# A gated cross-attention and mixture-of-experts block: one GpSimd operation, one PSUM bank and one TensorE product change places

### What does this kernel compute?

```python
def layernorm(x):                                   # over the last axis
    return (x - mean(x)) / sqrt(var(x) + 1e-5)

def xattn(q, k, v):                                 # k = v = context, 8 groups of 32 channels
    t, p, g = Wt @ v, Wp @ q, Wg @ k                # [256, 1024] per batch
    att = sum over a group of p * g
    y = Wz (block diagonal by group) @ (att * t)
    mu, var = mean and variance of y over its group
    return (y - mu) * rsqrt(var + 1e-5) * gn_w + gn_b + v

def ffn(x):                                         # x: [2048, 1024]
    top = softmax(x @ W_router.T), the 2 largest of 8, renormalised
    h = (x @ A_expert.T) * top                      # rank 16 each
    return x @ W_base.T + b_base + 2 * (h @ B_expert.T)

x = x + tanh(g_xattn) * xattn(layernorm(x), ctx, ctx)
x = x + tanh(g_ffn) * ffn(layernorm(x))
```

### What was edited?

Three moves, with no work added or removed. GpSimd takes the group rstd of batch 0 ahead of the low half of weight chunk 0 and no longer behind its first five slices. The row sums of the context of batch 2 go into the upper half of bank 5 and no longer into bank 3, so TensorE waits only for the banks of tile 0 of batch 0 before them; as bank 5 also holds a gram tile of batch 2, `center_s` of batch 2 waits until both tiles have been scaled. TensorE takes the last y product of batch 1 ahead of its weighted S.

```diff
--- before.py
+++ after.py
@@ -350,9 +350,9 @@
 
         def c_row_bank(b):
 
-            if early(b):
-                return bank[4 if b else 2][:, C:2 * C]
-            return bank[3 if is_batch(b, 2) else 2][:, 0:C]
+            if is_batch(b, 0, 1, 2):
+                return bank[(2, 4, 5)[b]][:, C:2 * C]
+            return bank[2][:, 0:C]
 
         def v_bank(b, m):
 
@@ -518,10 +518,9 @@
             pool.wait_ge(wm_hi, 1)
             nc.gpsimd.tensor_tensor(w_m[1][:, :, :], w_m_full[:, :, :], w_m[0][:, :, :].bitcast(F32),
                                     ALU.subtract).then_inc(wm_ready, 1)
+            rstd_group(0)
             half_low(0, 0)
-            half_low(0, 1, 1)
-            rstd_group(0)
-            half_low(0, 1, KH - 1, 1)
+            half_low(0, 1)
             half_low(1, 0, 2)
             rstd_x(1)
             half_low(1, 0, 2, 2)
@@ -853,7 +852,7 @@
             def center_s(b, t):
 
                 dve.wait_ge(c_row_done, count(1, b, 1))
-                dve.wait_ge(s_scaled_ready, count(T, b, t + 1))
+                dve.wait_ge(s_scaled_ready, count(T, b, T if is_batch(b, 2) else t + 1))
                 dve.wait_ge(x_shift_ready, count(T, b, t + 1))
                 to = sn_early[:, t, :] if early(b) else s_bank(b, t)
                 nc.vector.scalar_tensor_tensor(to, c_row_bank(b), x_shift[:, t:t + 1], s_scaled[:, t, :],
@@ -1396,8 +1395,9 @@
             first_chunk(0, 0)
             pe.wait_ge(s_scaled_ready, count(T, 1, T))
             first_chunk(0, 1)
+            pe.wait_ge(sn_ready, count(T, 1, T))
+            early_y(1, 3)
             early_weighted(1)
-            early_y(1, 3)
 
             def next_gram(b):
                 pe.wait_ge(banks_read, banks_read_by(b - 2, 0))
@@ -1434,7 +1434,7 @@
             rest(0, 0, True)
             rest(0, 1, True)
             first_chunk(1, 0)
-            pe.wait_ge(banks_read, banks_read_by(0, 1))
+            pe.wait_ge(banks_read, banks_read_by(0, 0))
             ctx_rows(2)
             next_gram(2)
             transposes(1, (2, 3))
```

### What did one profiled run look like?

The page is one execution under the profiler, slowest core; times in us unless marked ns, Lnnn a source line. Parts: engine busy times, 40 slices in busy tenths (PEclk is TensorE's granted clock), DMA queues, the critical chain, the costliest instruction groups (busy, mean ns, idle before and its releaser), DMA issues.

```text
span 383.0 us, 6246 instructions
## 1 busy us (share of the span) xinstructions
PE 365.7 (95%) x2146; PEld 346.3 (90%) x2146; DVE 241.7 (63%) x722; ACT 169.9 (44%) x283; POOL 178.1 (46%) x114
## 2 busy tenths in 40 slices
PE   8995899976999999999999999999999999999996
PEld 8672789976999989999899999999899999999996
DVE  1384987896568775766767665767667664562501
ACT  1553758721483446352582346452582352043030
POOL 0129399237450786137640685236840583031511
PEclk9999799996999999999999999999999999999999
DMA  7999902211561364040822237031731301001102
GB/s 278 351 387 382 384 9 110 68 43 56 167 218 56 112 215 171 1 138 28 278 105 63 101 130 248 6 110 55 254 129 55 110 18 39 0 2 55 56 0 110
DMA packets 20866, 48.80 MB, mean 127 GB/s; under 512 B 2160, under 2 KB 6384, under 8 KB 20848
## 3 DMA queue, kind: packets, MB, share of 16 engines
q1 hardware_dynamic: 20528, 48.54, 35.6%
q10 hardware_dynamic: 320, 0.03, 0.1%
HBM read 40.18 MB, written 8.39 MB: 127 GB/s over the span
## 4 chain that ended last, share of the span: by engine, by line
PE 76%; DVE 6%; SPq 4%; DMA 4%; POOL 4%; issue 3%; ACT 2%; POOLq 0%; DVEq 0%; ACTq 0%
PE bank L1173 56%; PE bank L1183 8%; PE bank L1289 5%; PE bank L1259 3%; DMA w_ext_raw<-in_w_ext_t 3%; DVE x L933 1%; DVE x_stats L939 1%; POOL cd_lo L480 1%; PE bank L1220 1%; PE bank L1229 1%; DMA out<-fin 1%; DVE x_stats L808 1%; POOL fin L503 1%; POOL cs_lo L475 1%; ACT y L625 1%
## 5 line engine op out<-in xcount | busy, mean ns | idle before, releaser
L1173 PE MATMUL bank<-w_ext_hi,xt_hi 128*128 128x384 f32 (+1 forms) x384 | 131.9, 343 | 0.9 <-ACT y L620 0.7
L1173 PE MATMUL bank<-w_ext_lo,xt_hi 128*128 128x384 f32 (+1 forms) x384 | 129.3, 337 | 0.0
L1173 PE MATMUL bank<-w_ext_hi,xt_lo 128*128 128x384 f32 (+1 forms) x384 | 129.2, 336 | 0.0
L1173 PEld LDWEIGHTS bank<-w_ext_hi,xt_hi 128*128 128x128 f32 x384 | 72.4, 189 | 2.6 <-ACT y L620 1.5
L1173 PEld LDWEIGHTS bank<-w_ext_hi,xt_lo 128*128 128x128 f32 x384 | 72.2, 188 | 0.2
L1173 PEld LDWEIGHTS bank<-w_ext_lo,xt_hi 128*128 128x128 f32 x384 | 72.1, 188 | 0.0
L503 POOL TENSOR_TENSOR fin<-fin,resid 128x1024 f32<-128x1024 f32 x15 | 35.9, 2393 | 33.2 <-ACT fin L651 19.8
L651 ACT ACTIVATE fin<-bank,fin_shift,fin_scale 128x384 f32<-128x384 f32 (+1 forms) x45 | 25.3, 631 | 39.5 <-PE bank L1289 25.4
L480 POOL TENSOR_TENSOR cd_lo<-cd_raw,cd_hi 128x1024 fp32r<-128x1024 f32 x10 | 23.8, 2401 | 25.7 <-ACT cd_hi L595 25.6
L625 ACT ACTIVATE y<-x,x_neg_mean 128x1024 f32<-128x1024 f32 x16 | 18.4, 1152 | 36.0 <-DVE x_var L946 35.3
L497 POOL TENSOR_TENSOR resid<-x,tf_bias 128x1024 f32<-128x1024 f32 x14 | 33.3, 2395 | 0.5
(11 more groups left out here) (140 smaller groups left out, 698.4 us busy)
## 6 DMA issues: line engine op xcount, KB each, us to landing
out<-fin SPq DMA_DIRECT2D x15, 512.0 KB, 2.8
cd_raw<-in_ctx_cols SPq DMA_DIRECT2D x14, 512.0 KB, 7.1
xd_raw<-in_x_cols SPq DMA_DIRECT2D x14, 512.0 KB, 7.9
cs_raw<-in_ctx SPq DMA_DIRECT2D x14, 512.0 KB, 5.5
x_w<-in_x SPq DMA_DIRECT2D x14, 512.0 KB, 3.3
w_ext_raw<-in_w_ext_t SPq DMA_DIRECT2D x4, 768.0 KB, 13.7
w_ext_raw<-in_w_ext_t SPq DMA_DIRECT2D x2, 784.0 KB, 12.5
cd_first<-in_ctx_cols SPq DMA_DIRECT2D x4, 256.0 KB, 4.3
```

The lines of the kernel that those rows point to most:

```text
L1173: last = nc.tensor.matmul(dst, w_at(weights[a], k), m_at(moving[c], k), start=(k == 0 and (a, c) == PARTS[0]), stop=(k == steps - 1 and (a ...
```

### How fast was the old version?

| | before |
|---|---|
| median of 3 runs | 386.35 us (385.97 to 387.89) |
| the profiled execution | 384.83 us, span 383.0 us |
| TensorE matmul busy | 365.7 us (95%) |
| VectorE, ScalarE, GpSimd busy | 241.7, 169.9, 178.1 us |
| granted TensorE clock, mean | 0.982 |
| HBM read, written | 40.18 MB, 8.39 MB |

### What was predicted before the run?

The prediction took the kernel to be bound by TensorE almost everywhere, with two long stalls. Its terms were 5.6 + 7.1 - 0.5 = 12.2 us, so 386.35 - 12.2 = 374.1 us, range 371.3 to 378.5.

### Did it help?

The edit saved 3.3% of the run time.

The changed kernel takes 373.39 us (median of 4 runs, 372.98 to 374.41), the kernel before 386.16 us beside it (384.40 to 387.89). The ratio is 0.9674, with a 95% interval of 0.9625 to 0.9722: 12.6 us less of 386.16 us, between 10.7 and 14.5. The profiled execution took 373.39 us at a span of 371.6 us, 11.4 us under the span before.

The account below looks back on a forecast made before the run.

Parts of the forecast that it names:

- The first step: First TensorE stall, for batch 0's centred rows: GpSimd's rstd about 6 us sooner, gain held to 5.6 us by GpSimd's pace.
- The second step: Second TensorE stall, at batch 2's ctx sums: 8.0 us of idle time and clock, capped at 7.1 by VectorE's context half.
- The third step: At the weighted S: a new wait on VectorE takes 0.5 us off the gain.
- The fourth step: Reordered y product: removes a 0.7 us wait ahead of the point where GpSimd holds TensorE back, so nothing added.
- The way in which the time could have stayed the same: Loads, GpSimd's splitting and VectorE's batch 2 chain set pace; both stalls return later at lower clock: 386.5 us, chance 0.03.

### Why was the prediction right?

The forecast was 374.1 us, 12.2 us less than before, and 373.39 us were measured, 12.6 us less by the ratio (10.7 to 14.5). The main cause is the end of two stalls of TensorE, 5.58 us for batch 0's centred rows and 5.70 us for the emptying of two banks, together with the low clock that followed each, less what GpSimd and VectorE then make TensorE wait. In the traces that is 4.97 us up to batch 0's b_up product and 6.87 us from there to the y products of batch 2, 11.84 us in all; the other 284 us stayed the same.

The first step said that GpSimd could take the rstd 6 us sooner, and that its own pace, not TensorE's, would cap the gain at the b_up product: 5.6 us. The cap was right and the size 0.6 us too high; the 5.6 us were not added up from GpSimd's rows, they are the size of TensorE's idle time. With the rstd alone moved, the stretch from batch 0's group variance to that product shrank by 5.00 us (34.96 for 39.96), the product waited 1.0 us for GpSimd, and the time fell by 4.7 us by the medians. The forecast gave the b_up split 0.3 us of slack; by the rows it is 0.14 us (67.04 to the product's start at 67.18). TensorE's own sum would have been 5.58 us of idle time, about 1.75 us of clock (5.85 us from the transposes to the next feed-forward product before, 4.10 after without its wait) and 0.7 us for the y copy, 8.0 in all; against it stand 0.58, 0.51, 0.72 and 1.02 us of new waits, which leaves 5.2. The chain of waits of the changed kernel shows the cap: from 39.91 us on it runs through GpSimd's splitting, up to the b_up product.

```profile
38.45 1.39 ACT w_ext_hi L664
39.91 2.00 POOL w_ext_lo L509 x2
41.90 1.03 POOL x_rstd L469 x2
42.93 1.97 POOL w_ext_lo L509 x2
44.89 1.64 POOL x_rstd L490
46.53 12.31 POOL w_ext_lo L509 x11
...
59.15 1.00 POOL w_ext_lo L509
60.15 2.35 POOL b_up_lo L532
62.54 1.66 PE bank L1288 x9
```

The columns are start, us and what. Between ScalarE's copy of a weight half, which ends at 39.84, and TensorE's product at 62.54, GpSimd holds all but 0.4 us. This is how the first two slices of that chain begin before, and then after:

```profile
44.50 1.98 POOL L509 TENSOR_TENSOR w_ext_lo<-w_ext_raw,w_ext_hi 128x384 fp32r<-128x384 f32 x2 [6.45 <-ACT w_ext_hi L665]
```

```profile
39.91 2.00 POOL L509 TENSOR_TENSOR w_ext_lo<-w_ext_raw,w_ext_hi 128x384 fp32r<-128x384 f32 x2 [0.64 <-ACT w_ext_hi L664]
```

From there to the end of the b_up split it took GpSimd 22.54 us before and 22.58 after, and 22.54 to 22.56 in every other kernel that leaves the split on GpSimd. So GpSimd's own pace is this fixed length, and what the change moved is its start, by 4.92 us from the group variance (17.28 to 12.36). That start is a matter of ScalarE: it copies the weight half directly behind its copy of the second tile's centred rows, which hangs on the rstd. The slack of GpSimd's splitting was the 6.45 us, of which 0.64 are left.

The term that was mis-sized is GpSimd's rstd and what follows it. It began 6.0 us sooner, as forecast, but the scale behind it came only 5.01 us sooner (6.97 us after the group variance before, 1.96 after). The rstd took 0.70 us before and 1.69 us now, since it begins at 27.79 beside VectorE's sum of the inputs (27.64 to 28.92), and ended 0.56 us after that row did. When VectorE was kept idle meanwhile, it took 0.70 us. Since the same stretch came out 0.56 us shorter in a kernel that leaves this part as it was before, by the state of its loads, the rstd's 1.0 us is the better shown of the two, and the missing 0.6 us is hardly more than that spread. VectorE's new residual of the second tile likewise took 2.03 us beside GpSimd's splitting, and 1.27 us before, when GpSimd was idle. The Trainium skill, "SBUF — State Buffer", section "Who interferes with whom", says that a VectorE instruction with two inputs in SBUF contends with a GpSimd instruction that reads SBUF, and that the port pair they share is an exclusive lock; the trace agrees for these rows, where the rstd ends 0.56 us after VectorE's row.

The second step took 5.7 us of idle time and 2.3 us of clock, 8.0 us, and capped them at 7.1 by VectorE's low half of the context of batch 2. Right: with the sums in bank 5 alone the stretch from the b_up product to the y products shrank by 6.84 us, and TensorE began the y products 0.10 us after that half was ready, there and in the changed kernel. With both stalls filled with dummy products and the waits kept, it shrank by 1.98 us, which is the clock's share; 5.70 + 1.98 less the new wait of 0.87 is 6.8.

The third step was to take off 0.5 us for a wait of the weighted S on VectorE. It did not come: in the changed kernel the low half of S was ready at 90.51 us, and TensorE, busy with the y products ahead of it until then, began the weighted S at 90.66.

```profile
89.76 0.75 DVE L863 TENSOR_TENSOR sn_lo<-bank,sn_hi 128x256 fp32r<-128x256 f32 x2
```

```profile
90.66 0.36 PE L1172 MATMUL bank<-sn_hi,w_p_hi 128*128 128x256 f32 x1
```

This and the 0.6 us too much of the first step nearly cancel: 5.6 + 7.1 - 0.5 was forecast, 4.97 + 6.87 measured. That the total came so close is in part luck.

The fourth step gave the reordered y product nothing. Right: alone it left the stretch up to the b_up product at 39.94 us for 39.96, its 0.7 us came back as 0.95 us at GpSimd's split, and its ratio of 0.9976 (0.9950 to 1.0002) is not told apart from 1. The way in which the time could have stayed the same, with both stalls taken again later, did not happen; the new waits of TensorE are of 1.0 us at most, and the clock stayed at 1.00.

What stays open is how much more the stretch up to the b_up product would give if GpSimd were faster: moving its b_up split (2.38 us) to VectorE made its weight slices slower (14.61 us for 13.64) and won 0.20 us in this stretch, nothing in the time. What the longer rstd costs the whole is open as well: the run that brought it back to 0.70 us had to move a sum of the inputs, which made the second tile late.

### What carries over to other kernels?

Price a removed stall as its idle time plus the clock behind it, and then look for the next engine whose work the product needs: its ready time, already in the trace of before, is the cap, and here it was good to 0.3 us on VectorE's side. Where that engine has a fixed chain of rows ahead of the product, as GpSimd's 22.6 us here, ask what starts the chain: here a copy of ScalarE, itself behind the work that was moved. Where an operation of GpSimd moves to another place, look at what VectorE does at that moment, because a short row can wait for a long one, and work that is moved off GpSimd onto VectorE can be paid back in GpSimd's other rows.

### What did the runs show of the hardware?

GpSimd's operation on 128x2 elements took 0.70 us with VectorE idle and 1.69 us beside a VectorE row of 128x1024 with two inputs. Its 12 weight slices took 12.6 us where one such row of VectorE began and ended within them, 13.6 where two did, and 14.6 with three, so about 1.0 us for each; where the second ran over their end, the b_up split behind them took 3.4 us instead of 2.4. TensorE's clock stayed at 1.00 behind a wait of 1.70 us (the changed kernel with the b_up split on VectorE), read 0.71 over the 5.8 us from 39.4 us in the kernel with a wait of 2.08 us before 39.53 (a mean of 0.995 and 0.994 over two of its four executions, 1.000 and 0.999 over the others), and 0.50 around the end of the wait of 5.7 us; small products of the identity through a stall held it at 1.00.
